# Row sums inverted, stored and loaded earlier, and maxima transposed behind the out projection, in a gated attention kernel

**Trace summary.** The page is one execution under the profiler, slowest core; times in us unless marked ns, Lnnn a source line. Parts: engine busy times, 40 slices in busy tenths (PEclk is TensorE's granted clock), DMA queues, the critical chain, the costliest instruction groups (busy, mean ns, idle before and its releaser), DMA issues.

```text
span 4039.0 us, 106083 instructions
## 1 busy us (share of the span) xinstructions
PE 3781.5 (94%) x37116; PEld 3231.9 (80%) x37116; DVE 3129.1 (77%) x6294; ACT 1850.6 (46%) x2332; POOL 3229.0 (80%) x2352
## 2 busy tenths in 40 slices
PE   1189999999999999999999999999999999999997
PEld 1178888888888888888888888888888888888886
DVE  8967777777777777777777777777777777777774
ACT  0034445444444444445444444444445444444443
POOL 1058888888888888888888888888888888888885
PEclk9999999999999999999999999999999999999998
DMA  9666666666666666676676666667666666666664
GB/s 414 284 158 185 175 191 182 182 192 172 190 178 187 189 175 190 175 191 182 179 193 173 189 179 186 190 172 191 176 191 183 178 190 175 191 178 186 190 164 121
DMA packets 439547, 764.18 MB, mean 189 GB/s; under 512 B 69964, under 2 KB 108748, under 8 KB 437452
## 3 DMA queue, kind: packets, MB, share of 16 engines
q1 hardware_dynamic: 393976, 741.93, 64.9%
q10 hardware_dynamic: 45536, 21.79, 2.1%
HBM read 272.44 MB, written 84.16 MB: 88 GB/s over the span
## 4 chain that ended last, share of the span: by engine, by line
PE 36%; SPq 31%; DMA 12%; DVE 7%; POOL 7%; issue 7%; DVEq 0%; ACT 0%; POOLq 0%; ACTq 0%
SPq L285 21%; PE psum L991 15%; DMA rsum_all<-rsum_rows 10%; SPq L293 6%; PE psum L1040 6%; PE psum L1012 6%; PE psum L1053 5%; POOL og_lo L472 3%; POOL og L468 3%; DVE gn_stats L692 3%; SPq L298 2%; DVE stage_q L774 2%; SPq L278 1%; PE psum L1068 1%; DMA xs<-in_x_dram 1%
## 5 line engine op out<-in xcount | busy, mean ns | idle before, releaser
L754 DVE TENSOR_REDUCE neg_max<-psum 128x2 f32<-128x512 f32 x2048 | 1308.9, 681 | 244.0 <-PE psum L1040 243.9
L480 POOL TENSOR_TENSOR key_sums<-probs 128x1024 f32<-128x1024 f32 x512 | 1226.2, 2395 | 293.7 <-ACT probs L540 292.0
L540 ACT ACTIVATE probs<-psum 128x1024 f32<-128x1024 f32 x1024 | 1050.1, 1025 | 609.7 <-PE psum L1053 608.7
L1040 PE MATMUL psum<-ks,qs 97*128 97x256 f32 x4096 | 665.4, 285 | 10.2 <-DMA ks<-stage_k 7.3
L1053 PE MATMUL psum<-qs,ks 99*128 99x256 f32 x4096 | 668.6, 286 | 5.5 <-ACT probs L540 3.7
L1040 PEld LDWEIGHTS psum<-ks,qs 97*128 97x128 f32 x4096 | 597.5, 191 | 63.2 <-issue 9.4
L1053 PEld LDWEIGHTS psum<-qs,ks 99*128 99x128 f32 x4096 | 563.3, 192 | 7.7 <-ACT probs L540 4.8
L1068 PE MATMUL psum<-probs,v 128*32 128x256 f32 x8192 | 498.5, 384 | 1.8 <-issue 1.8
L468 POOL TENSOR_TENSOR og<-og_raw,rsum_all 128x512 f32<-128x512 f32 x256 | 327.5, 1279 | 154.6 <-DMA rsum_all<-rsum_rows 148.3
L796 DVE RECIPROCAL rsum<-psum 128x128 f32<-128x128 f32 x256 | 243.7, 952 | 248.9 <-PE psum L1083 248.9
L472 POOL TENSOR_TENSOR og_lo<-og,og_hi 128x512 fp32r<-128x512 f32 x256 | 330.2, 1290 | 120.3 <-ACT og_hi L556 120.1
(11 more groups left out here) (138 smaller groups left out, 7923.1 us busy)
## 6 DMA issues: line engine op xcount, KB each, us to landing
qs<-stage_q SPq DMA_DIRECT2D x1536, 128.0 KB, 2.4
ks<-stage_k SPq DMA_DIRECT2D x1530, 128.0 KB, 2.7
xs<-in_x_dram SPq DMA_DIRECT2D x16, 4096.0 KB, 20.6
xt<-in_x_dram SPq DMA_DIRECT2D x128, 512.0 KB, 4.0
xb<-in_x_dram SPq DMA_DIRECT2D x128, 512.0 KB, 3.5
rsum_all<-rsum_rows SPq DMA_DIRECT2D x256, 256.0 KB, 3.1
out_dram<-xb SPq DMA_DIRECT2D x128, 512.0 KB, 2.9
rsum_rows<-rsum ACTq DMA_DIRECT2D x256, 64.0 KB, 2.4
```

What stands on the lines that cost most here:

```text
L480: nc.gpsimd.tensor_tensor(key_sums[:, m, :, :], probs[:, m, 0, :, :], probs[:, m, 1, :, :], ALU.add)\
L540: nc.scalar.activation(probs[:, unit // 2, unit % 2, :, :].rearrange("p g q -> p (g q)"), st_psum.rearrange("p b n -> p (b n)"), ACT.Exp). ...
L754: nc.vector.tensor_reduce(neg_max[:, :, unit + 4 * h], sm_psum[:, h, :].rearrange("p (q k) -> p q k", q=NQ), X, ALU.max, negate=True).then ...
L1040: last = nc.tensor.matmul(sm_psum[:, h, q * S:(q + 1) * S], qs[par][0:ROWS_MAX, head, col * S + q * P:col * S + (q + 1) * P], ks[par][0:RO ...
```

**Starting point.**

- time, median of 3 runs: 4037.26 us (4036.42 to 4038.19)
- profiled execution, its time / its span: 4040.76 us / 4039.0 us
- TensorE (PE) busy: 3781.5 us, 94%
- GpSimd (POOL) busy: 3229.0 us, 80%
- VectorE (DVE) busy: 3129.1 us, 77%
- ScalarE (ACT) busy: 1850.6 us, 46%
- chain that ended last, by engine: PE 36%, SPq 31%, DMA 12%, DVE 7%, POOL 7%, issue 7%
- granted TensorE clock: 0.995 of full

**Reference program.**

```python
x = x + _L0_conv_ref(_gn(x), mask, ln_w, ln_b, wq, wk, wv, wg, bg, wo, bo)

# inside _L0_conv_ref, m being the group-normalised x
m_norm = (m - mu) * jax.lax.rsqrt(var + EPS) * ln_w + ln_b
q = _to_heads(m_norm @ wq.T, B, s, i, h, d)       # k and v likewise
gate = jax.nn.sigmoid(_to_heads(m_norm @ wg.T + bg, B, s, i, h, d))
logits = jnp.einsum('bihqd,bihkd->bihqk', q, k) / sqrt(d)
logits = jnp.where(pair_mask, logits, -1e9)
attn = jax.nn.softmax(logits, axis=-1)
o = jnp.einsum('bihqk,bihkd->bihqd', attn, v)
o = o * gate * mv
o = ... @ wo.T + bo
```

**Patch.** In the loop body of a pair:

- SyncE issues the load of the previous odd column's inverted row sums first of all, ahead of the output store and of the first three stack DMAs of k.
- ScalarE issues the store of these sums behind the first exponential of the pair instead of the second.
- VectorE inverts them ahead of the first maxima instead of behind the second.
- TensorE transposes the maxima of column c + 1 behind the first out projection instead of ahead of it. This is the call in the half of the body that works on the even column; the one in the other half stays.

```diff
--- before.py
+++ after.py
@@ -330,14 +330,12 @@
             load_x(3)
 
             def body(pair, half, par, first, left):
+                if not first:
+                    load_rsum(2 * pair - 1, 1)
                 if not (isinstance(pair, int) and pair < 2):
                     store_out(pair - 2, par)
                 if left >= 1:
-                    stack_k(pair + 1, 1 - par, (0,))
-                if not first:
-                    load_rsum(2 * pair - 1, 1)
-                if left >= 1:
-                    stack_k(pair + 1, 1 - par, (1, 2, 3))
+                    stack_k(pair + 1, 1 - par, range(4))
 
                 sp.wait_ge(s_stored[par], 16 * half + 1)
                 load_residual(pair, half, par)
@@ -631,9 +629,8 @@
                 exps(c, 0)
                 if not first:
                     og_hi(c - 2, 0)
+                    store_rsum(c - 1, 1)
                 exps(c, 1)
-                if not first:
-                    store_rsum(c - 1, 1)
                 exps(c, 2)
                 if left >= 1:
                     drain_hi("g", 0, pair + 1, 1 - par)
@@ -838,14 +835,14 @@
 
             def body(pair, half, par, first, left):
                 c = 2 * pair
+                if not first:
+                    reciprocal(c - 1)
                 maxes(c + 1, 0)
                 if left >= 1:
                     if not first:
                         drain("k", 1, pair + 1, 1 - par)
                     drain("v", 0, pair + 1, 1 - par)
                 maxes(c + 1, 1)
-                if not first:
-                    reciprocal(c - 1)
                 maxes(c + 1, 2)
                 if left >= 1:
                     drain("v", 1, pair + 1, 1 - par)
@@ -1107,9 +1104,9 @@
                     run_st(c, 0, par, unit)
                     if left >= 1:
                         run_job(kind, number, pair, 1, par)
-                run_shift(c + 1)
                 if not first:
                     run_job("out", 0, pair, -1, par)
+                run_shift(c + 1)
                 run_weighted(c, 0, pair, par)
                 run_sums(c, True)
```

**Estimate beforehand.** It took a ring over the pairs (SyncE's issues, row-sum load, GpSimd, out and q projections) as the bound. 128 pairs at 0.15 to 0.2 us, 19 to 26 us off 4037, gave 4015 us, 8 in 10 between 3988 and 4036.

**Effect.** The kernel now needs 0.73% more time.

The changed kernel takes 4067.97 us (4065.86 to 4069.85, 6 runs) against 4037.73 us of the kernel before in the same session: the ratio is 1.0073, 95% interval 1.006 to 1.0086. It is 0.7% slower, some 30 us, or 0.24 us in each of 128 pairs.

The account below looks back on a forecast made before the run.

Parts of the forecast that it names:

- That og_lo was the wait to remove, and that earlier sums remove it: At the odd column's out projection: earlier sums end its wait for og_lo, at most 48.7 us, 0.39 us a pair.
- That the k stack would let half of this gain through: At score matmuls awaiting the last k stack: SyncE's chain closes 0 to 0.4 us behind, leaving about 0.2 us a pair.
- the 0.2 us of the forecast: At the odd column's out projection: half of the og_lo wait counted as gain, about 0.2 us a pair.
- That the later transposition costs little: Even column's maxima: transposed some 1.5 us later, their rows arrive within 0.3 us of the need; little taken for it.
- The strongest way to a slower end: Odd column's score matmuls: shift rows 0.8 us late, outweighing og_lo by 0.3 us a pair, about 4075 us; slower 0.11.

**Why the prediction was wrong.**

**The main cause.** The kernel is slower because SyncE issues the load of the row sums and the 512 KB output store both ahead of all twelve stack DMAs of k, instead of the store alone, with the load behind the first three. The twelve issues then take 7.83 us together instead of 7.50, and the last k stack lands 0.2 to 0.3 us later. The second group of score matmuls for the next pair needs it, and there was 0.1 us of slack on the mean: before, these matmuls could start at about 18.24 us of the pair (counted from its first score matmul) by the stack and at 18.36 by TensorE's own work. The stack was the later of the two in 42 of 120 pairs before, in 71 of 119 in the changed kernel, and in all 120 with the changed order and the maxima transposed where they were. That last kernel took 4061.94 us (ratio 1.0061 to the kernel before), 23 of the 30 us. With only the earlier inversion and store of the sums, and SyncE's old order, it was 4040.86 us against 4039.7 us of the kernel before (ratio 1.0003). With the new order but the output store moved behind the k stacks it was 3981.06 us (ratio 0.9856), 81 us less than with the store ahead of them.

**That og_lo was the wait to remove, and that earlier sums remove it: right.** The prediction had the odd column's out projection wait for og_lo, the last step of GpSimd's multiplication by the row sums, because the sums were loaded late. It had waited 48.7 us. With the sums early and the maxima transposed where they were, that wait was gone and the projection started at 16.02 us of the pair instead of 16.37.

**That the k stack would let half of this gain through: right in kind, wrong in size, and this is the step that failed.** The prediction knew that SyncE's chain of issues and the landing of the last k stack hold the pair 0 to 0.4 us behind og_lo. It took this chain as long as before, because the same number of DMAs is issued ahead of the last k stack, let this stack land when it had, and gave no price for a later landing. Had it landed at 18.00 us as before, the scores behind it could have started at about 18.24 us (an estimate: landing plus the 0.23 to 0.24 us seen between the two) against 18.43 before, and 0.19 us a pair would have been gained, the 0.2 us of the forecast. With the new order and the maxima transposed where they were it landed at 18.30 us, the scores started at 18.53, and 0.1 us was lost there. The number of issues was the same and their length was not: the second and the fourth k issue took 0.76 us instead of 0.67 and 0.61, the twelve 7.83 us instead of 7.50, while the time from the last issue to its landing stayed at 2.58 us (2.57 before). With the store moved behind them the twelve took about 7.3 us.

**That the later transposition costs little: right for the kernel's time, with the wrong margin.** The even half's maxima reach the score matmuls through two small DMAs (the shift rows), and the prediction put their landing within 0.3 us of the need, on either side. Before the change they landed at 13.95 us against a need at 14.76; moved 1.45 us later they are about 0.6 us late. The delay was forecast right; the landing was not, since it had these rows land like the other transfers, at 2.3 to 2.7 us, and they took 2.8 to 2.9 us on the mean. By itself this move made the kernel 8 us slower (4047.54 us, ratio 1.002), because the wait mostly lies where the one for og_lo had been (48.7 down to 9.8 us). With the rest of the change around it, it adds some 6 us (4067.97 against 4061.94 us), which is not clear of noise: the ratios to the kernel before, 1.0073 and 1.0061, have intervals that overlap.

**The strongest way to a slower end: the sign came true, mostly for another reason.** It had the shift rows late in every pair by 0.8 us and the loss in that, at about 4075 us. They are late, in nearly every pair, but this alone is about a quarter of the loss; the k stack carries the rest. That 4075 us lies near the measured 4067.97 us is luck. The prediction had named the path through the k stack, and used it only as a limit to the gain.

**What stays open.** That SyncE's order is the cause is shown; which part of the order is, is not. No run puts the store first, then the load, then the twelve k stacks, or moves the store behind them in the kernel before. And no run changes the changed kernel itself, with its late transposition, by the store alone.

**What to carry to other kernels.**

When a DMA is moved forward in an in-order queue, ask what it is now ahead of, and treat every transfer that is needed within some tenths of a microsecond of its landing as bound by it, even when the means show a little slack: here the pairs scattered, and a third of them had none. Equal counts of issues are not equal time. A big transfer with slack belongs behind the small ones that are waited for: the output store was needed only 9 us later, and moving it behind the k stacks, with the sums early and the transposition in its old place, took the kernel from 4061.94 to 3981.06 us, 1.4% below the kernel before. And waits in one stretch of an in-order engine don't add: a new one ahead of an old one first fills the old one's time.

**What the runs showed of the hardware.**

The issue of a 128 KB stack DMA takes 0.60 us on SyncE, and it stretches with what has been issued around it. With the 256 KB load of the row sums and the 512 KB store both issued just ahead, the twelve k issues took 7.83 us together, and single ones 0.78 to 0.87 us in the pair shown. With the load alone ahead they took 7.32 us. With the store alone ahead and the load behind the first three they took 7.50 us in the kernel before and 7.36 us where the sums had been stored earlier. So most of the stretch came only with the two right behind each other, and not with the store by itself; whether their order matters was not tried. The store too was slower in that company: its median from issue to landing was 2.9 us before and 3.6 us in the changed kernel.

An issue on one engine can also stretch those on another: with the store issued from ScalarE, two of the q stack issues on SyncE that lay behind it went from 0.60 to 1.01 and 0.91 us on the mean, which took back some of what the shorter queue gave. The Trainium skill, DMA: Bandwidth & Descriptors, section "Issuing engines are not separate DMA queues", says that DMAs started by different engines run on the same 16 DMA engines and interleave. This case agrees as far as it goes, since a store in ScalarE's queue disturbed SyncE's issues. Which part of the path (the engines or the making of descriptors) stretches an issue was not tried.

The two rows of 8 KB that carry the maxima take long for their size: from the second issue to the landing 2.87 us on the mean before the change (11.08 to 13.95 us of the pair), and 3.09 us in the pair of the changed kernel shown above. The median of the 128 KB q stacks is 2.4 us, that of the k stacks 2.7 us before and 2.8 us after the change.
